# Heads innermost in the copies of the transposed attention probabilities

**Profiler page.** The page is one execution under the profiler, slowest core; times in us unless marked ns, Lnnn a source line. Parts: engine busy times, 40 slices in busy tenths (PEclk is TensorE's granted clock), DMA queues, the critical chain, the costliest instruction groups (busy, mean ns, idle before and its releaser), DMA issues. The chain is left out here.

```text
span 890.1 us, 14154 instructions
## 1 busy us (share of the span) xinstructions
PE 686.8 (77%) x4606; PEld 521.2 (59%) x4606; DVE 434.1 (49%) x1183; ACT 284.2 (32%) x648; POOL 246.8 (28%) x330
## 2 busy tenths in 40 slices
PE   3789888888886418999996200399549999999995
PEld 2557666666663306888885100388445677666773
DVE  1355555555564282666766349366542333333331
ACT  0244454444454222434423100154302222222221
POOL 2334344344443000434343100134111222222211
PEclk9899999999999557999998555599758999999998
DMA  8111001011100000000000677332421111111110
GB/s 339 32 32 32 21 28 30 20 32 32 32 1 1 1 0 3 1 0 0 0 0 0 31 270 330 64 88 85 171 96 42 42 48 54 54 53 44 48 42 18
DMA packets 21542, 49.31 MB, mean 55 GB/s; under 512 B 12451, under 2 KB 12581, under 8 KB 20719
## 3 DMA queue, kind: packets, MB, share of 16 engines
q1 hardware_dynamic: 17583, 33.21, 12.8%
q0 software_dynamic: 3328, 10.23, 3.8%
q10 hardware_dynamic: 576, 5.15, 1.5%
HBM read 38.72 MB, written 9.86 MB: 55 GB/s over the span
## 5 line engine op out<-in xcount | busy, mean ns | idle before, releaser
L1793 ACT ACTIVATE work<-psum,cst 128x128 f32<-128x128 f32 x208 | 56.6, 382 | 144.1 <-PE psum L1708 144.1
L1695 PE MATMUL psum<-arena_w,work 128*128 x208 | 96.7, 609 | 1.0 <-DVE work L1747 1.0
L1719 PE MATMUL psum<-arena_w,work 128*128 x416 | 94.2, 379 | 0.4 <-ACT work L1793 0.4
L609 ACT COPY arena_w<-psum 37x592 f32<-37x592 f32 x66 | 76.5, 1159 | 54.4 <-PE psum L393 53.6
L1719 PEld LDWEIGHTS psum<-arena_w,work 128*128 128x128 f32 x416 | 77.1, 190 | 10.5 <-issue 1.1
L1352 PE MATMUL psum<-tokens,work 111*111 (+1 forms) x88 | 15.8, 305 | 73.0 <-POOL work L1320 71.8
L1756 DVE COPY work<-psum 128x512 f32<-128x512 f32 x52 | 36.0, 692 | 70.9 <-PE psum L1695 70.9
L1657 POOL DMA_INDIRECT out<-work,row_i x26 | 25.7, 987 | 161.0 <-DVE work L1769 161.0
L329 PE MATMUL psum<-arena_w 128*111 128x256 f32 x264 | 63.0, 390 | 8.7 <-DMA arena_w<-in_pack 8.7
L692 POOL TENSOR_TENSOR arena_w<-arena_w,work 101x592 f32<-101x592 f32 x33 | 39.5, 1197 | 91.5 <-DVE work L551 91.5
L1695 PEld LDWEIGHTS psum<-arena_w,work 128*128 128x128 f32 x208 | 38.6, 196 | 40.4 <-issue 40.4
(11 more groups left out here) (213 smaller groups left out, 1342.2 us busy)
## 6 DMA issues: line engine op xcount, KB each, us to landing
arena_w<-in_w SPq DMA_DIRECT2D x2, 4096.0 KB, 13.8
arena_w<-in_x SPq DMA_DIRECT2D x22, 333.0 KB, 2.9
x_rows<-tokens SPq DMA_DIRECT2D x22, 192.0 KB, 2.0
arena_w<-in_pack ACTq DMA_DIRECT2D x1, 2420.0 KB, 8.4
cst<-in_packc ACTq DMA_DIRECT2D x1, 1727.0 KB, 13.0
arena_w<-in_pack SPq DMA_DIRECT2D x1, 1024.0 KB, 7.5
arena_w<-in_pack ACTq DMA_DIRECT2D x1, 818.5 KB, 7.8
work<-a_rows SPq DMA_DIRECT2D x22, 32.4 KB, 2.0
```

The source lines that it names most:

```text
L609: nc.scalar.copy(pt.rearrange("p (m t c e) -> p c m t e", m=2, t=TOK, e=2)[:, :, :, :, e], turns_bank[e * HP:e * HP + TOK, :].rearrange("p ...
L1695: mm = nc.tensor.matmul(bank[2 * j + f][:, :], xgt[j][:, k * 128:(k + 1) * 128], arena_w1[:, bass.ds(expert * (2 * FF) + (k * FF + f * 512 ...
L1719: mm = nc.tensor.matmul(bank[7][:, 0:D], ht[j][:, g * 128:(g + 1) * 128], arena_w2[:, bass.ds(expert * (FC * D) + g * D, D)], start=(g == ...
L1793: nc.scalar.activation(ht[j][:, g * 128:(g + 1) * 128], bank[4 + f][:, k * 128:(k + 1) * 128], ACT.Gelu, bias=cst[:, bass.ds(expert * FC + ...
```

**Starting point.**

- time, median of 3: 902.04 us
- profiled execution, its own time: 892.15 us
- its span: 890.1 us
- mean granted clock of TensorE: 0.867
- TensorE busy: 686.8 us (77%)
- VectorE busy: 434.1 us (49%)
- ScalarE busy: 284.2 us (32%)
- GpSimd busy: 246.8 us (28%)
- L609, the copies of probabilities, x66: 76.5 us busy

**Reference program.**

```python
q = (jnp.einsum('bte,oe->bto', x, Wq) + bq) * scaling
kv = jnp.einsum('bte,oe->bto', x, Wkv) + bkv
k, v = (kv[..., :HEAD_DIM], kv[..., HEAD_DIM:])
qr = q.reshape(bsz, NUM_HEADS * tgt_len, HEAD_DIM)
attn_probs = jax.nn.softmax(jnp.einsum('brd,bsd->brs', qr, k), axis=-1)
attn_output = jnp.einsum('brs,bsd->brd', attn_probs, v)
attn_output = attn_output.reshape(bsz, NUM_HEADS, tgt_len, HEAD_DIM)
attn_output = attn_output.transpose(0, 2, 1, 3).reshape(bsz, tgt_len, EMBED_DIM)
out = jnp.einsum('bte,oe->bto', attn_output, Wo) + bo
```

**Change tried.** Two access patterns change. In `prob`, head f*8+h moves from slot f*8+h to slot 2h+f, so that one chunk of 128 columns holds heads h and h+8 where it held heads 2c and 2c+1. The copies write head e*8+c of token t to place t*16+e*8+c of `pt`, where each pass wrote every second place, and they walk the chunks innermost, the tokens outside them. The content of `pt` stays the same, as do the number of instructions and their elements.

```diff
             def probs_of(p):
-                return prob[p % 2].rearrange("p (f h s) -> p f h s", f=2, h=HH)[:, :, :, 0:TOK]
+                return prob[p % 2].rearrange("p (h f s) -> p f h s", f=2, h=HH)[:, :, :, 0:TOK]
...
                     nc.scalar.copy(
-                        pt.rearrange("p (m t c e) -> p c m t e", m=2, t=TOK, e=2)[:, :, :, :, e],
-                        turns_bank[e * HP:e * HP + TOK, :].rearrange("p (c m t) -> p c m t", c=HH, m=2)[:, :, :, 0:TOK]
+                        pt.rearrange("p (m t e c) -> p m t e c", m=2, t=TOK, e=2)[:, :, :, e, :],
+                        turns_bank[e * HP:e * HP + TOK, :].rearrange("p (c m t) -> p m t c", c=HH, m=2)[:, :, 0:TOK, :]
                     ).then_inc(p_copied, 1)
```

**Forecast.** TensorE was taken to set the attention stage's pace, with 36.2 us of waits ahead of the value matmuls. Savings of 0.6, 0.6 and 0.2 us a round, 15 us in eleven rounds, gave 887 us, between 879 and 903.

**After the run.** New time over old: 0.966, so faster.

The changed kernel took 869.95 us (median of 4, 866.52 to 873.94) against 902.02 us: a ratio of 0.966, 95% interval 0.961 to 0.971 (the two medians alone give 0.964). It is 32 us faster, where 15 us were forecast and 879 us was the low end of the range. Executions of the kernel before lie between 889 and 911 us in this study, and the slowest (two of the seven beside the first four experiments, five of the seven beside the last two) are left out of the comparisons.

A forecast was written before the change was run, and what follows sets the result against it.

The forecast's parts named there:

- The copies set the start of the value matmuls: Attention stage: value matmuls start just after the pair's second ScalarE copy (168.79 after 168.68 us); waits there total 36.2 us.
- The copy pays for its single writes 64 bytes apart: ScalarE copies of probabilities: writing runs of eight, with a nearly free stepped PSUM read, takes 1,159 ns to about 700.
- The rival: ScalarE copies: 512-byte PSUM steps cost more than the write saves; 1,500 ns a copy, near 918 us; slower 0.12.
- The new slots of heads do nothing else: Probability buffer of L541: new head order keeps runs of 37 and leaves reductions, scaling and transposes as they were.
- 1.4 us a round, 15 us in all: Attention rounds: 0.6 us saved for each of the second and third mix, 0.2 for the first; eleven rounds.
- The sum: Attention stage: only shorter waits counted, 1.4 us a round, 15 us in eleven; no clock term.

The follow-up runs named there:

- the first four experiments: Changed kernel with old walk, 900.02 us; kernel before with new walk, 869.31; changed kernel, only second copy in new walk, 873.17; kernel before with four extra matmuls a wait, 889.45.
- the last two: Kernel before with two extra matmuls in each of two waits, 880.43 us; kernel before unchanged, profiled again, 893.51 us in the profiled execution.

**Why the prediction was wrong.**

The forecast was 887 us, from 15 us saved; measured were 869.95 and 32. The main cause of the outcome is the walk of the copies alone: with the new walk and the old slots of heads the kernel took 869.31 us, with the new slots and the old walk 900.02. It works in two ways, of which the forecast had one. The stage runs in rounds of three image pairs; for each pair two ScalarE copies gather the transposed probabilities, and TensorE's value matmuls wait for both.

- *The copies set the start of the value matmuls, though the trace blames others.* Right. The waits ahead of these matmuls fell from 1.26 and 1.08 us to 0.77 and 0.51, and they still start 0.1 us behind the second copy of their pair.
- *The copy pays for its single writes 64 bytes apart, and a stepped read of PSUM is nearly free, so it takes about 700 ns.* Right in kind: 766 ns from 1,159, and 690 with the old slots. The rival, that steps of 512 bytes in PSUM cost more than the write saves, did not come about: with such a read and the old slots the copy takes no longer than the exponential of as many elements from SBUF, 711 ns. That the write was what cost is argued and not isolated, as no run changed the read alone: plain copies of 148 and 444 elements, at 284 and 528 ns, put one of 592 at about 650 ns, an estimate, far below 1,159. The Trainium skill ("SBUF — State Buffer", "Door 1: The DMA port swizzle") states that accesses within one 16-byte line of SBUF run at full bandwidth and that each step into a new line pays, so that fp32 elements can be strided for free only within such a line; the copy's writes agree, 690 ns at 8 bytes a step and 1,159 at 64, and no run tries a step between.
- *The new slots of heads do nothing else.* True for VectorE, 775 ns with either. They cost the copy itself 77 ns, and the round 0.17 us.
- *1.4 us a round, 15 us in all.* Mis-sized a little: rounds without a dip went from 22.92 to 21.85 us, 1.07 us. The second and third wait gave 0.48 and 0.59 us, near the 0.6 taken for each; the first, taken at 0.2, gave nothing, as its copies end ahead of the embedding matmuls in both kernels. That is 9.6 us in the nine rounds compared. With the gaps at both ends of the stage, of which some closed because TensorE itself was at its low clock there, the idle time ahead of all value matmuls fell by 14.3 us, from 36.2 to 21.9.
- *The sum took every other instruction of a round to keep its duration.* This is the step that failed: a term of 8.9 us in nine rounds, nearly as much as the shorter waits gave there, stood at nothing. The clock granted to TensorE fell to 1.2 GHz for about 3.5 us in two of three rounds of the kernel before, which made these rounds 1.48 us longer, about 1 us a round on average. The forecast had no term for it, though the dips depend on the very waits that it shortened. With shorter waits the dips went away. That TensorE's idling causes them, and not the copy, is shown by filling these waits with two matmuls that nobody reads and leaving the copies slow: rounds of 22.86 us, no dips, 880.43 us, about 11 us under executions of the kernel before at 889 to 893. The Trainium skill ("TensorE: Matmul & The Clock Gate", "Part 1: The HAM clock gate") states that the low clock is the default and that activity releases it; the trace agrees, with a granted clock of 1.00 throughout these rounds once the waits were filled.

Dips against TensorE's idle time at these two waits in a round, in all kernels of the study: 2.34 us (the kernel before in two profiles, and the new slots alone), dips in six rounds of nine, five of eight and five of eight; 1.58 us (only the second copy fast), one of nine; 1.28 us (the change), none from 75 us on; 1.11 us (walk alone), none from 73 us on; 0.54 us (waits filled with two matmuls), none from 73 us on; no idle time (filled with four), none. A longer stretch of low clock in the first rounds comes and goes by execution: of two profiles of the unchanged kernel, one has it and one does not.

So the steps are: 890 us for a fast execution of before, 880 when the dips go (filled waits), 870 when the copy's own delay goes too. The remaining 12 us of the 32 lie between the faster executions of the kernel before and its median of 902. In those at 901 to 902 us its mean granted clock was 0.855 to 0.857, at 890 us 0.872, while the kernels without dips kept within 8 us (866.5 to 873.9, 868.1 to 871.3, 878.4 to 881.3). That points to still more time at the low clock, but no execution near the median was profiled, so where it lies, and whether it is that alone, stays open.

**What to carry to other kernels.**

When a strided copy holds up TensorE, look at which side has the short step. Here the ScalarE copy was faster (690 or 766 ns against 1,159) when it walked so that its writes to SBUF were close together and took the long step on the PSUM read; try that walk first. When waits of TensorE shrink or grow, price the clock as well as the wait: list the rounds, see which have a dip, and ask whether the change moves the idle time that goes with them. A cheap test is to fill the wait with matmuls that nobody reads, sized from the trace so that they end ahead of what is waited for.

**What the runs showed of the hardware.**

- ScalarE copies 592 elements a partition, in 37 partitions, from PSUM to SBUF in 690 ns with a read step of 512 bytes and a write step of 8 bytes; in 766 ns with that read and runs of eight adjacent elements that start 64 bytes apart; in 1,159 ns with runs of 37 read and single elements written 64 bytes apart. Adjacent elements were not the best of these: one regular step of 8 bytes was.
- TensorE work of no use made the kernel faster by keeping the clock: two matmuls of 128x256 in each of two waits, 1.02 us for a pair, took the attention rounds from a mean of 23.9 us to 22.86. Four of them, 1.89 us, overran the waits and gave all of that back in each round.
- A dip of about 3.5 us at half the clock lengthened its round by 1.48 us, a little less than the 1.75 us that it would cost if all of it fell on matmuls that set the pace; that the rest fell on waits was not looked at.
